# A graph network kernel: order of two groups of ScalarE instructions in the opening dense pass

## The edit

Input rows first, third layer's rows second.

In ScalarE's list for the opening dense pass, `xn` of step i - 1 now stands ahead of `hn` of step i - 4. Waits, data, buffers and the instructions themselves stay as they are, and so do the lists of the other engines.

```diff
             unrolled(q.steps, [
+                (1, xn),
                 (4, hn),
-                (1, xn),
                 (0, roots, LATE),
                 (7, x3),
                 (4, copy(q, "ev", "tr", lambda r: ring(A2_, r % 2), wide(4), "yw", 2))])
```

## The computation

```python
def _layernorm(x, axis=-1, eps=1e-05):
    m = jnp.mean(x, axis=axis, keepdims=True)
    v = jnp.var(x, axis=axis, keepdims=True)
    return (x - m) / jnp.sqrt(v + eps)
...
def _L0_gnn_ref(h, edge_src, edge_dst, W, gamma, beta):
    u = jax.ops.segment_sum(h[edge_src], edge_dst, num_segments=N_NODES)
    h1 = jax.nn.relu(u @ W.T) + h
    return _layernorm(h1) * gamma + beta
...
x = _layernorm(x + _L0_gnn_ref(x, src, dst, ...), axis=-1)
x = _layernorm(x + _L1_gnn_ref(x, ..., src, dst), axis=-1)
x = _layernorm(x + _L2_gnn_ref(x, src, dst, ...), axis=-1)   # hn @ W_self + h_neigh @ W_neigh + b
x = _layernorm(x + _L3_gnn_ref(x, edge_index, edge_type_9, ...), axis=-1)   # a GRU cell
```

## Where the time went without the edit

| what | value |
|---|---|
| measured time, median of 3 | 3374.11 us |
| profiled execution, its time and its span | 3369.56 us, 3367.8 us |
| busy share of the span | VectorE (DVE) 86%, TensorE (PE) 76%, ScalarE (ACT) 75%, GpSimd (POOL) 56% |
| busy from 600 to 800 us, inside the pass | VectorE 192.2, ScalarE 190.4, TensorE 170.8, GpSimd 157.5 us of 200 |
| granted TensorE clock there | 0.91 of full speed |
| ScalarE in 200 to 1000 us: `xn`, `hn`, `x3`, mean of one | 521 ns, 472 ns, 515 ns |
| VectorE in 200 to 1000 us: the shift of line 924, of line 929, mean of one | 902 ns, 165 ns |
| ScalarE idle in 200 to 1000 us, for the shift of line 924 | 36.7 us |

### One profiled run, no edit

How to read it: one execution, slowest core, us unless ns; L and a number is a source line. 1 busy time by engine, 2 the same in 40 slices (tenths; PEclk the granted TensorE clock), 3 DMA queues, 4 the chain that set the end, 5 groups by cost and what they waited for, 6 DMA issues and landing times. The chain is left out here.

```text
span 3367.8 us, 50596 instructions
## 1 busy us (share of the span) xinstructions
PE 2571.0 (76%) x10375; PEld 1468.2 (44%) x10375; DVE 2911.7 (86%) x13068; ACT 2518.3 (75%) x6221; POOL 1887.6 (56%) x1727
## 2 busy tenths in 40 slices
PE   1688888888888677778850567885777888699995
PEld 0354444444444444334420554443666444344442
DVE  4899999999999799869997897998998799677775
ACT  0699999999999678778872346888999788645453
POOL 0777777777777667647762004774000677334445
PEclk7899998899989888889985778997888999899997
DMA  1365655554444434436632994665453455433331
GB/s 45 105 195 182 203 144 149 152 152 152 152 152 156 157 120 142 119 115 173 174 118 65 291 293 139 174 175 168 127 156 126 144 173 174 119 95 97 103 101 55
DMA packets 230394, 490.88 MB, mean 146 GB/s; under 512 B 54642, under 2 KB 113138, under 8 KB 230086
## 3 DMA queue, kind: packets, MB, share of 16 engines
q1 hardware_dynamic: 178886, 410.12, 38.0%
q0 software_dynamic: 51200, 77.54, 10.0%
HBM read 277.95 MB, written 211.32 MB: 145 GB/s over the span
## 5 line engine op out<-in xcount | busy, mean ns | idle before, releaser
L588 POOL DMA_INDIRECT S<-t,homei x600 | 633.4, 1056 | 775.1 <-issue 763.9
L1271 PE MATMUL PS<-BUF,whT 128*128 128x512 f32 x1476 | 694.3, 602 | 3.9 <-ACT BUF L1564 3.9
L1286 PE MATMUL PS<-ident,BUF 128*128 128x128 f32 x2952 | 424.8, 289 | 258.8 <-ACT BUF L1564 81.5
L796 DVE BATCH_NORM_STATS2 st<-BUF 128x6 f32<-128x128 f32 x2952 | 599.6, 274 | 7.9 <-DMA BUF<-in_x_dram 3.9
L1286 PEld LDWEIGHTS PS<-ident,BUF 128*128 128x128 f32 x2952 | 348.4, 149 | 430.3 <-issue 235.9
L1271 PE MATMUL PS<-BUF,ident 128*128 128x512 f32 x984 | 534.1, 669 | 0.0
L1675 ACT ACTIVATE BUF<-BUF,nm,rs 128x128 f32<-128x128 f32 x984 | 392.3, 479 | 50.4 <-DVE nm L997 50.1
L1271 PE MATMUL PS<-bias,ones 3*128 3x512 bf16 x492 | 206.9, 420 | 276.7 <-ACT BUF L1564 108.8
L1271 PE MATMUL PS<-wsc,BUF 128*128 128x128 f32 x1968 | 370.4, 328 | 0.0
L1271 PEld LDWEIGHTS PS<-BUF,whT 128*128 128x128 f32 x1476 | 260.2, 192 | 233.7 <-issue 227.7
L602 POOL DMA_INDIRECT out_dram<-BUF,sci x200 | 196.5, 982 | 264.8 <-ACT BUF L1675 139.6
(11 more groups left out here) (226 smaller groups left out, 4868.6 us busy)
## 6 DMA issues: line engine op xcount, KB each, us to landing
t<-BUF SPq DMA_DIRECT2D x147, 520.0 KB
BUF<-t SPq DMA_DIRECT2D x147, 512.0 KB, 4.2
t<-BUF SPq DMA_DIRECT2D x122, 512.0 KB
BUF<-in_x_dram SPq DMA_DIRECT2D x97, 512.0 KB, 4.3
out_dram<-BUF SPq DMA_DIRECT2D x97, 512.0 KB
BUF<-keep_d SPq DMA_DIRECT2D x50, 512.0 KB, 5.7
BUF<-same_d SPq DMA_DIRECT2D x25, 512.0 KB, 5.9
BUF<-take_d SPq DMA_DIRECT2D x25, 512.0 KB, 4.7
```

What stands on the lines that cost most here:

```text
L588: g_.indirect_dma_start(out=S[:, t, 0:width], out_offset=None, in_=table[:, :], in_offset=bass.IndirectOffsetOnAxis(ap=index[:, t:t + 1], ...
L796: ins = v.bn_stats(stats[:, j, :], src_[:, j, :])
L1271: return te.matmul(o, a, b, start=start, stop=stop)
L1286: ins = te.transpose(o[:, j, :], source[:, j, :], ident[:, :])
```

## Forecast, written ahead of the run

VectorE was taken to pace the opening pass, with ScalarE also about 95% busy. Pairs of steps growing from 21.1 to 22.8 us, 1.7 us over 49 pairs, add about 80 us; forecast 3445 us, range 3365 to 3475.

## On the chip

The kernel now needs 2.8% more time.

The kernel after takes 3465.93 us (median of 4 runs, 3461.61 to 3471.47) against 3372.57 us for the kernel before on the same chip: ratio 1.0277, 95% interval 1.0259 to 1.0296, 93 us slower. The loss lies in the opening pass: its last square roots start at 1244.1 us, 1150.6 us before.

What follows compares the result with a forecast made beforehand.

Steps and rivals of the forecast that it cites:

- the collision it named: Opening pass: GpSimd's multiplication by gamma, 2.9 us earlier, holds VectorE's factors and square-root arguments; about 80 us; slower had chance 0.76.
- The period: Opening pass: a pair of steps becomes 2 x 9.8 + 1.1 + 2.1 = 22.8 us at least, against 21.1.
- The first hold: In one step of a pair, the multiplication holds VectorE's factors and square-root arguments about 1.1 us; the step becomes 10.95 us.
- The second: The next multiplication, 12.54 us after, starts at 5.0 us and holds the second or third square-root argument about 2 us.
- TensorE adds little: Opening pass: the third layer's rows end 3.2 us later, delaying the statistics behind TensorE's matmuls about 0.4 us in some steps.
- a lower clock: TensorE in the opening pass: the later rows cost more than about 0.4 us where the clock is lower; no size given.
- The other side of the forecast: Multiplication slips between arguments and shifts; ScalarE's 10.05 us sets the pace, 0.5 us back in 98 steps, 3325 us; faster 0.14.

## Review

### Why the prediction was right, and where its steps were not

**The main cause is the collision it named.** The forecast was 3445 us in a range of 3365 to 3475, because GpSimd's multiplication by gamma, which follows ScalarE's scaled input rows, would come 2.9 us earlier and lie over VectorE's factors and arguments of the square roots instead of over a shift. Measured: 3465.93 us against 3372.57, 93 us slower where 72 had been forecast. ScalarE's waits for VectorE's arguments and shifts rose from 79 to 167 us, which is nearly all of it. After the change the factors last 1.16 and 1.88 us in turn, 0.15 when free, and ScalarE waits for the square roots' arguments. With TensorE kept busy by twelve more transposes a step, so that its granted clock was 0.98 and VectorE's wait for the sum in PSUM fell from 74 to 21 us, the new order still took 3468.6 us; with gamma then multiplied into only one of the eight rows as well, it took 3326.0 us. The multiplication thus costs 143 us in its new place, and in the old order the same cut gave back 57 us (3370.9 to 3314.3). The difference, 86 us, is the price of the place, and is enough for most of the 93. It compares a pair of kernels that has the twelve transposes with a pair that hasn't; the old order with them wasn't run, but there VectorE waited only 9 us for the sum. The Trainium skill, SBUF — State Buffer, section on the two separate sides, says that VectorE and GpSimd share one pair of SBUF ports under an exclusive lock, which a VectorE instruction with two SBUF inputs takes against a GpSimd instruction that reads SBUF. The traces agree: factors and shift, with two inputs in SBUF, end with the multiplication, while the addition of terms, which has one of its two inputs in PSUM (2.16 us for eight with a multiplication over them, 2.15 without), isn't held.

**The period was nearly right, and one term of it too small.** At least 22.8 us were forecast for a pair of steps, 1.7 more than before; the pair read in the trace took 23.27, and over the whole pass a pair took about 1.9 us more (93 us over 49 pairs). The working gave about 80 us, 3454 us in all, so the forecast of 3445 lay below its own sum without a reason. The first hold was sized at 1.1 us and is 1.0 (1.16 less 0.15). The second was to fall on the second or third argument; it falls on the factors, ahead of them. There are two reasons: VectorE waits 1.08 us for the sum in that iteration, and a hold starts before the multiplication's own row does. With the wait gone (the run with the transposes alone) the factors at 717.90 are held for 3.05 us to the end of a multiplication that is recorded only from 718.51. So the factors no longer get past, and all three arguments follow the hold (720.86 to 721.65 us, 0.8 us) where only the last of them was to. That is, as an estimate, the 0.5 us by which this pair was missed.

**The step that failed: "TensorE adds little".** The prediction moved the third layer's rows 3.2 us later, took TensorE's work behind them at its old length, and found 0.4 us in some steps. It named a lower clock, but gave it no price. VectorE's statistics of the sum wait for those matmuls. The later rows leave TensorE idle for 2.96 us in every second iteration of the stretch shown; the granted clock in 200 to 1000 us falls from 0.93 to 0.89, the next four matmuls of the sum take 3.28 us instead of 1.98, and VectorE's waits for the sum go from 9 to 74 us. By itself that is a limit nearly as strong as the collision: with gamma cut to one row of eight, and so with next to no collision, the new order takes 3432.6 us, 60 more than the whole kernel took before the change, and the old order 3314.3. With the twelve transposes, which shorten the idle, the new order takes 3326.0 us, so it is the clock that costs the time and not the later rows as such. The Trainium skill, TensorE: Matmul & The Clock Gate, section on HAM oscillation, describes a matmul kernel that falls back to half rate in each wait for data and starts the next burst slow. The traces agree in this: after an idle of 3.28 us the eight transposes took 1.97 us, where 1.09 is their time at a granted clock of 1.00, and the granted clock was 0.50. But a long idle right ahead isn't the only case: the kernel before the change also had them at 1.91 us, at a granted clock of 0.50, with no idle right ahead of them.

**Why the failed step didn't spoil the sum.** The two losses don't add. VectorE waits for the sum just ahead of its factors, and the factors wait for the end of the same multiplication: a microsecond of the first is a microsecond less of the second. With the input rows left out of the sum, which shortens it, the waits fell by 47 us, and the durations of factors, first argument and shift rose by 49. Removing the lower clock alone changed nothing (3468.6 against 3465.9 us, on two chips), nor did a shorter sum (3465.2 us); removing the multiplication alone gave back 33 us, and both together 140 us. A ledger of waits and holds in one trace (65 us of waits, 37 us of holds) would have put most of the loss on TensorE, though taking that wait away alone gives nothing back. The prediction had not foreseen this: that the term it left out is hidden behind the collision, and so didn't take the time past its range, was luck.

**The other side of the forecast was mispriced.** It said that if the multiplication slipped past the arguments, ScalarE's 10.05 us a step would set the pace, 3325 us. In the new order the place alone couldn't bring this: with hardly any multiplication left the time was 3432.6 us, and only with the clock kept up as well was it 3326.0. Nor does it help to hold the multiplication back until the third layer's rows are made: 3502.1 us. There the late sum pushes VectorE's factors under the following multiplication, and the granted clock falls to 0.81.

Left open: the multiplication held back together with the transposes wasn't run, so whether the old time comes back that way isn't known; nor was the old order with the transposes; and the 12 us between 3326.0 and 3314.3 us aren't assigned.

### What to carry to other kernels

When an instruction moves, follow what it releases on other engines as well: here 2.9 us on ScalarE moved a GpSimd instruction from one small VectorE instruction to others that ScalarE's next square roots wait for. Look for instructions of 0.15 us that sometimes last 1 to 3 us and end together with one of GpSimd's. When a wait grows beside such a hold, don't add the two up; take each away alone and both together, as only the four times (neither taken away, each alone, both) tell whether they lie side by side or one behind the other. And when work reaches TensorE later, look at what idle that leaves ahead of it, and price a case in which the matmuls behind it run at the lower clock, instead of taking their durations from the old trace.

### What the runs showed of the hardware that was not expected

A hold can begin before the GpSimd row that causes it. Timeline of the new order with twelve transposes a step:

```profile
717.90 3.05 DVE L947 TENSOR_TENSOR BUF<-rsj,sdj 128x16 f32<-128x16 f32 x1
718.51 2.39 POOL L618 TENSOR_TENSOR BUF<-BUF,gam_b 128x1024 f32<-128x1024 f32 x1
```

The factors start 0.61 us ahead of the multiplication's recorded start and end with it, at 720.95 and 720.90, though free they would have been done by 718.05. In 150 to 1050 us of the kernels with the whole multiplication, no factors were held that started more than 0.63 us ahead of its row. The Trainium skill, Perfetto Trace Analysis, section on the GPSIMD instruction, calls the span that a profile gives for such an instruction unreliable. These two rows fit that: what holds VectorE began before the recorded start.

An instruction with one SBUF input can be held as well, and by the issue of a gather. The same kernel's timeline, later:

```profile
787.30 0.98 POOL L637 DMA_INDIRECT home_d<-sid,sci  x1 [0.30 <-issue]
...
787.84 2.86 DVE L908 TENSOR_SCALAR arg<-mvj 128x24 f32<-128x24 f32 x1
788.28 2.38 POOL L618 TENSOR_TENSOR BUF<-BUF,gam_b 128x1024 f32<-128x1024 f32 x1
```

The first argument, a tensor_scalar in fp32, lasts 2.86 us instead of 0.17, to the end of the multiplication. It starts while GpSimd still issues a gather, and that alone can hold it: in the kernel that holds the multiplication back it starts at 713.17 and lasts 0.45 us, to 713.62, where GpSimd's issue from 712.64 ends. The factors, with two SBUF inputs, aren't held by such an issue: 0.16 us at 787.66 here. A reciprocal, also from one SBUF input, wasn't held even by the multiplication: 0.39 us at 716.38 under the multiplication of 714.54 in the kernel that holds the multiplication back. The prediction had counted the inputs alone.
